# Layer 1 attention: the first two score products and choices of a step among the value products of the step before, three engines' programs unrolled

### Which function is being tuned?

```python
x2 = x                                   # what layer 0 leaves
h = layernorm(x2) * (1 + ca) + sa
q, k, v = h @ q_w.T + q_b, h @ k_w.T + k_b, h @ v_w.T + v_b
ph = mean of h from the start of its chunk of 32 rows up to the row
pk, pv = ph @ pk_w.T + pk_b, ph @ pv_w.T + pv_b
# of each row: scores with the row before, the 64 rows before, the phrase key
scores = q . k[t-64 .. t-1] / 16         # top 16 of them are kept
all_sc = [q . k[t-1], top 16 scores, q . pk[t-1]] / 16
w = softmax(all_sc)
out = w @ [v[t-1], v of the top 16, pv[t-1]]
x3 = x2 + ga * out
h3 = layernorm(x3) * (1 + cb) + sb       # and the logits of 12 experts
```

### What does the change do?

TensorE takes the first two score products of a step after the second of the four value products in the step before (`first_scores`). VectorE takes the first choice of the next step between the second and the third value tile, and the second choice after the last `finish`. ScalarE's exponentials move with them: those of tile 0 to the end of the step before, those of tile 1 to the step's start, and those of tile j + 2 behind the turned probabilities of tile j. ScalarE, GpSimd and VectorE get all 16 steps written out (`write_steps`); TensorE and the DMA queue keep the loop. The addition and multiplication of the modulation stay on VectorE. `choose` is the same function as before, moved out of `step`.

```diff
+def write_steps(step):
+
+    for it in range(ALL_STEPS):
+        step(it, it % 2, it // 2, it + 1 < ALL_STEPS, it + 2 < ALL_STEPS)
...
+                def first_scores(it, i):
+
+                    pe.wait_ge(wide_out, at((it + 1) * WIDE))
+                    score(it, i, 0)
+                    score(it, i, 1)
...
                 def step(it, i, r, front, norm):
 
-                    pe.wait_ge(wide_out, at((it + 1) * WIDE))
-                    score(it, i, 0)
-                    score(it, i, 1)
                     if front:
                         turn(it + 1, 1 - i)
                         wide(it + 1, 1 - i, 0)
...
                                 if n == 1 and not is_first(it):
                                     pe.wait_ge(logits_used, at(it))
                                 values(it + 1, n)
+                                if n == 1:
+                                    first_scores(it + 1, 1 - i)
...
+                first_scores(0, 0)
                 run_steps(pe, step)
...
                 def step(it, i, r, front, norm):
                     if front:
                         copy_turned(it + 1)
-                    exponents(it, 0)
+                    exponents(it, 1)
                     if front:
                         carry(it + 1, 1 - i)
                         copy_wide(it + 1, 1 - i, 0)
@@ -2243,8 +2252,8 @@
                     for j in range(NT):
                         act.wait_ge(probs_turned, at(it * NT + j + 1))
                         act.copy(probs_T[j % 2][:, :, :].rearrange("p c q -> p (c q)"), pt_ps[:, 0:2 * P]).then_inc(probs_T_ready, 1)
-                        if j + 1 < NT:
-                            exponents(it, j + 1)
+                        if j + 2 < NT:
+                            exponents(it, j + 2)
                         if j == 0 and not is_first(it):
                             root3(it - 1)
                         if front and j < NT - 1:
@@ -2254,6 +2263,8 @@
                             copy_h3(it - 1)
                         if norm and j == 2:
                             root(it + 2)
+                    if front:
+                        exponents(it + 1, 0)
 
...
+                exponents(0, 0)
+                write_steps(step)
...
-                run_steps(pool, step)
+                write_steps(step)
...
-                def take_values(seq, it, i):
-                    seq.done(vec.tensor_copy(v[i][:, 0, 0:DIM], v[1 - i][:, NT, 0:DIM]))
-                    seq.wait()
-                    for j in range(NT):
+                def take_values(seq, it, i, part):
+                    if part == 0:
+                        seq.done(vec.tensor_copy(v[i][:, 0, 0:DIM], v[1 - i][:, NT, 0:DIM]))
+                        seq.wait()
+                    for j in range(part * NT // 2, (part + 1) * NT // 2):
                         vec.wait_ge(v_done, at(it * NT + j + 1))
                         seq.tell(vec.tensor_tensor(v[i][:, 1 + j, :], v_ps[j % 2][:, :], row_bias[:, :], ALU.add), v_used, it * NT + j + 1)
...
+                def choose(it, j):
+
+                    i = j
+                    mask = band[:, bass.ds(it, 1), :].rearrange("p a c -> p (a c)") if j == 0 else band[:, 1, :]
+                    vec.wait_ge(scored, at(it * NT + j + 1))
+                    seq.done(vec.scalar_tensor_tensor(scores[i][:, :], sc_ps[j % 2][:, 0:SPAN], DIM ** -0.5, mask, ALU.mult, ALU.add))
...
                 def step(it, n, r, front, norm):
-
-
-                    start = (2 if front else 1) * NORM_STEPS + CARRY_STEPS
-                    seq = Chain(vec, order, start if is_first(it) else it * VEC_STEPS + start - SCALE_STEPS)
-                    seq.wait()
-
-                    def choose(j):
...
-                    choose(0)
-                    choose(1)
                     vec.wait_ge(x_in[n], at((r + 1) * 64))
                     before = not is_first(it)
                     for j in range(NT):
                         weigh(j)
                         if j + 2 < NT:
-                            choose(j + 2)
+                            choose(it, j + 2)
                         if norm and j == 2:
                             moments_of(seq, it + 2, n, r + 1)
...
                     if norm:
                         normalize(seq, it + 2, n)
                     if front:
-                        take_values(seq, it + 1, 1 - n)
+                        take_values(seq, it + 1, 1 - n, 0)
+                        choose(it + 1, 0)
+                        take_values(seq, it + 1, 1 - n, 1)
                     finish(NT - 1)
+                    if front:
+                        choose(it + 1, 1)
                     moments_of_x(seq, it, n)
-                    if norm and before:
-                        assert seq.steps == VEC_STEPS, seq.steps
...
-                take_values(seq, 0, 0)
-                run_steps(vec, step)
+                take_values(seq, 0, 0, 0)
+                take_values(seq, 0, 0, 1)
+                choose(0, 0)
+                choose(0, 1)
+                write_steps(step)
...
-                seq = Chain(vec, order, ALL_STEPS * VEC_STEPS - SCALE_STEPS)
-                vec.wait_ge(var3_ready, at(ALL_STEPS))
                 normalize_x(seq, last, 1)
                 take_logits(seq, last)
```

More of the change, by code:

```diff
@@ L1946, in build_window_attention @@
 def build_window_attention(nc, d, logits):
-    NORM_STEPS, CARRY_STEPS = 16, 1
-    MOMENT_STEPS, SCALE_STEPS = 10, 6
-    VEC_STEPS = 54 + MOMENT_STEPS + SCALE_STEPS
     WIDE = 8
@@ L2268, in _ @@
                     copy_wide(0, 0, n)
-                run_steps(act, step)
+                exponents(0, 0)
+                write_steps(step)
                 root3(ALL_STEPS - 1)
@@ L2338, in take_logits @@
                                                gate_b[:, :].unsqueeze(1).broadcast_to([P, NT, ALL_EXPERTS]), ALU.add), logits_used, it + 1)
-                def step(it, n, r, front, norm):
-                    start = (2 if front else 1) * NORM_STEPS + CARRY_STEPS
-                    seq = Chain(vec, order, start if is_first(it) else it * VEC_STEPS + start - SCALE_STEPS)
-                    seq.wait()
-                    def choose(j):
[L2349 to L2368, removed]
@@ new lines, in choose @@
+                def choose(it, j):
[3 more added lines that the diff above has]
+                    seq.done(vec.scalar_tensor_tensor(scores[i][:, :], sc_ps[j % 2][:, 0:SPAN], DIM ** -0.5, mask, ALU.mult, ALU.add))
+                    seq.tell(vec.tensor_scalar(one[i][:, PH:PH + 1], sc_ps[j % 2][:, SPAN:SPAN + 1], DIM ** -0.5, None, ALU.mult), sc_used, it * NT + j + 1)
+                    seq.wait()
+                    vec.sem_inc(passed, 1)
+                    seq.done(vec.max(top[i][:, 0, :], scores[i][:, :]))
+                    seq.wait()
+                    vec.sem_inc(passed, 1)
+                    seq.done(vec.match_replace(rest[i][:, 0, :], top[i][:, 0, :], scores[i][:, :], TAKEN))
+                    seq.wait()
+                    vec.sem_inc(passed, 1)
+                    seq.done(vec.max(top[i][:, 1, :], rest[i][:, 0, :]))
+                    seq.done(vec.tensor_tensor(one[i][:, MAX:MAX + 1], one[i][:, PH:PH + 1], top[i][:, 0, 0:1], ALU.max))
+                    seq.wait()
+                    seq.done(vec.tensor_scalar(one[i][:, MAX:MAX + 1], one[i][:, MAX:MAX + 1], -1.0, None, ALU.mult))
+                    seq.wait()
+                    vec.sem_inc(passed, 1)
+                    seq.tell(vec.match_replace(rest[i][:, 1, :], top[i][:, 1, :], rest[i][:, 0, :], TAKEN), rest_ready, it * NT + j + 1)
@@ L2423, in _ @@
                 normalize(seq, 0, 0)
-                assert seq.steps == NORM_STEPS, seq.steps
                 moments_of(seq, 1, 1, 0)
                 normalize(seq, 1, 1)
-                take_values(seq, 0, 0)
-                run_steps(vec, step)
+                take_values(seq, 0, 0, 0)
[3 more added lines that the diff above has]
+                write_steps(step)
                 last = ALL_STEPS - 1
-                seq = Chain(vec, order, ALL_STEPS * VEC_STEPS - SCALE_STEPS)
-                vec.wait_ge(var3_ready, at(ALL_STEPS))
                 normalize_x(seq, last, 1)
```

### Where does the old version spend its time?

One profiled execution on the slowest core, in us unless ns is written; L12 is line 12 of the kernel. 1 busy time (PEld: TensorE's weight loads), 2 busy tenths in 40 slices (PEclk: granted clock), 3 DMA queues, 4 the chain that ended last, 5 costly groups with the idle time before them and its releaser, 6 DMA issues. The chain is left out here.

```text
span 3493.6 us, 109335 instructions
## 1 busy us (share of the span) xinstructions
PE 2539.2 (73%) x42388; PEld 1878.3 (54%) x42388; DVE 2058.2 (59%) x5552; ACT 1338.1 (38%) x3189; POOL 890.0 (25%) x1201
## 2 busy tenths in 40 slices
PE   5988886358888847656576278877788348999990
PEld 2555554345555536542334255655556338999990
DVE  2387987846666635447203357777767584555557
ACT  3666674236666634424001034334444102222223
POOL 0222232115555531100000001111111005666660
PEclk8999996555555558777676589889889589999995
DMA  2457788854444445641595732212221422222218
GB/s 100 157 188 264 256 316 289 282 176 103 97 108 101 97 138 178 187 158 48 238 416 221 271 122 64 63 50 64 63 64 55 144 77 82 87 86 87 51 39 291
DMA packets 351523, 513.20 MB, mean 147 GB/s; under 512 B 119980, under 2 KB 270031, under 8 KB 345608
## 3 DMA queue, kind: packets, MB, share of 16 engines
q1 hardware_dynamic: 264616, 300.41, 26.1%
q0 software_dynamic: 67008, 175.87, 15.5%
q10 hardware_dynamic: 19744, 35.13, 2.7%
HBM read 319.51 MB, written 198.33 MB: 148 GB/s over the span
## 5 line engine op out<-in xcount | busy, mean ns | idle before, releaser
L1106 ACT ACTIVATE ss_write_ps<-ss_state,ss_gammas 128x64 f32<-128x64 f32 x1024 | 263.3, 303 | 195.9 <-DVE ss_state L1154 195.9
L2768 PE MATMUL se_up_ps<-se_xT,se_w 128*128 128x128 f32 x2176 | 267.7, 277 | 0.0
L477 PE MATMUL dc_rows_ps<-dc_weights,dc_hT 128*128 128x512 f32 x512 | 260.8, 634 | 6.4 <-ACT dc_rows L606 5.1
L2776 PE MATMUL se_y_ps<-se_w,se_aT 128*128 128x256 f32 x1088 | 257.2, 379 | 0.0
L2768 PEld LDWEIGHTS se_up_ps<-se_xT,se_w 128*128 128x128 f32 x2176 | 256.4, 194 | 0.1
L2833 DVE COPY se_w<-mx_weights 128x2048 f32 x136 | 167.5, 1232 | 145.0 <-issue 132.5
L2731 POOL DMA_INDIRECT scratch_picked<-se_y,se_give x136 | 200.2, 1472 | 70.5 <-issue 52.3
L1154 DVE TENSOR_TENSOR ss_state<-ss_write_ps,ss_block_mask 128x128 f32<-128x128 f32 x512 | 129.6, 291 | 135.0 <-PE ss_write_ps L1071 135.0
L1071 PE MATMUL ss_write_ps<-ss_solved,ss_k_rows 16*64 16x64 f32 x4096 | 180.6, 322 | 38.0 <-DVE ss_solved L1149 38.0
L2776 PEld LDWEIGHTS se_y_ps<-se_w,se_aT 128*128 128x128 f32 x1088 | 196.4, 190 | 21.1
L2725 POOL DMA_INDIRECT se_xs<-scratch_h,se_take x136 | 141.3, 1039 | 256.0 <-DVE se_take L2850 244.3
(11 more groups left out here) (364 smaller groups left out, 5655.6 us busy)
## 6 DMA issues: line engine op xcount, KB each, us to landing
ex_w<-in_w_all SPq DMA_DIRECT2D x64, 1024.0 KB, 21.0
scratch_rows<-dc_rows POOLq DMA_DIRECT2D x64, 512.0 KB, 6.1
scratch_vw<-dc_out POOLq DMA_DIRECT2D x64, 512.0 KB, 6.3
dc_c_rows<-scratch_rows SPq DMA_DIRECT2D x64, 384.0 KB, 5.7
ss_wq_rows<-scratch_vw SPq DMA_DIRECT2D x128, 128.0 KB, 2.3
scratch_picked<-wa_zeros ACTq DMA_DIRECT2D x32, 512.0 KB, 14.5
cb_y<-scratch_picked SPq DMA_DIRECT2D x32, 512.0 KB, 8.8
dc_x<-in_x SPq DMA_DIRECT2D x16, 512.0 KB, 5.2
```

Source lines behind the costliest of these rows:

```text
L477: mm = pe.matmul(to, hT[i][:, k, :], weights[:, k, columns], start=(k == 0), stop=(k == HALVES - 1), skip_group_check=True)
L1106: ins = act.activation(write_ps[b][:, k, 0:WIDTH], state[b][:, k, :], ACT.Copy, scale=gammas[i][:, b, k, c:c + 1])
L2768: mm = pe.matmul(up_ps[i % 2][:, c * P:(c + 1) * P], w[i % (2 * AHEAD)][:, k * DFF + c * P:k * DFF + (c + 1) * P], xT[i % 2][:, k, :], sta ...
L2776: mm = pe.matmul(y_ps[i % 2][:, 0:DIM], aT[i % 2][:, c, :], w[i % (2 * AHEAD)][:, HALVES * DFF + c * DIM:HALVES * DFF + (c + 1) * DIM], st ...
```

### What were the times without the change?

| | before |
|---|---|
| median time | 3483.39 us |
| profiled execution: time / span | 3495.82 / 3493.6 us |
| TensorE matmul busy | 2539.2 us (73%) |
| VectorE busy | 2058.2 us (59%) |
| ScalarE busy | 1338.1 us (38%) |
| GpSimd busy | 890.0 us (25%) |
| attention of layer 1, stretch 2348 to 2391 us of the span | matmul 35.62, VectorE 31.83, ScalarE 18.37 of 43 us; granted TensorE clock 0.92 |
| first and last choice of the attention | 2047.6 and 2730.5 us |

### Did it help?

About level: a run takes 0.45% less time than it did.

The changed kernel took 3468.12 us (median of 5 runs, 3466.07 to 3479.42) beside 3484.64 us for the kernel before (5 runs): a ratio of 0.9955, 95% interval 0.9943 to 0.9968, so faster by 0.45%. The forecast was 3457 us within 3438 to 3478.

A forecast was written before the change was run, and what follows sets the result against it. The prediction took VectorE's order of work as the bound, with TensorE next to it. From 3483.4 us it took 25 for edges and 5 for steps, giving 3453, then added back 4 for TensorE's clock: 3457 us, range 3438 to 3478.

The forecast's parts named there:

- The loop edges: VectorE's issue waits behind loop jumps go once unrolled; with a seventh edge and TensorE's slow restarts, 25 us gained.
- The moved choices: First choice fills VectorE's wait for the third value product, score products fill TensorE's idle time: 3 to 4 us a step.
- The late root: ScalarE's root comes behind choice 2's exponents; VectorE waits 2.5 us, giving back nearly all of the moved choice.
- the price of TensorE's clock: TensorE may run at its lower clock behind a longer wait for the second probabilities: 4 us taken back in all.
- a step keeps 0 to 1 us of the new order: Net of moved work and ScalarE's shifted order per step: 0 to 1 us kept, 5 us in 15 steps.
- The exponents of choice 3: On ScalarE, these exponents hold up the wide copies by about 0.9 us a step.
- The strongest way to the other side: Unrolled code stalls as often as edges did; later root with slow clock costs 1.4 us a step: 3504 us; slower, 0.08.

The follow-up runs named there:

- the fastest kernel of the study: Changed kernel with the root ahead of choice 2's exponents, expert products behind the third tile's value product, GpSimd's phrase product in two halves: 3402.0 us, ratio 0.9747.

### Why was the prediction right on the sum and off in its terms?

The kernel went from 3484.64 to 3468.12 us. The main cause: writing out the programs of VectorE, ScalarE and GpSimd took about 2.3 us off an average step of the attention, and the new order of work put 1.4 us back, because ScalarE's square root now comes too late. The written-out programs alone, in the old order, gave a ratio of 0.9897 to the kernel before, where the whole change gave 0.9955; the whole change with the root moved ahead again gave 0.9809.

The account, in the mean length of a step (one profiled execution of each of four kernels, 15 steps):

| from, to | step (us) | times 15 |
|---|---|---|
| before, to the three programs written out | 44.51 to 42.21 | -34.5 us |
| that, to the same with the root behind the exponents of choice 2 | 42.21 to 46.77 | +68.4 us |
| that, to the whole change (first two choices and score products moved) | 46.77 to 43.63 | -47.1 us |
| sum | 44.51 to 43.63 | -13.2 us |

The medians differ by 16.5 us, of which this stretch holds 13.2. The split holds in this sequence alone: in the loop the new order changed a step by -0.1 us (44.51 to 44.41), and writing that order's programs out then took 0.8 us off it.

**The loop edges.** The prediction put 25 us on seven edges, from the 4.07 us that VectorE waited on issue behind one. There were five such waits, of 4.07 to 4.93 us, together 22.3; the sixth of its list is 0.31 us long and no edge. The term was right in kind and, in the old order, 9.5 us too small: with the programs written out the steps between two edges got shorter too. Every second one went to 41.7 us from some 43.7, because the products of the last two value tiles took 3.72 us at full clock instead of 5.41. With VectorE's program alone written out the ratio was the same 0.9897, and the step 42.73 us: most of the gain is VectorE's. The Trainium skill ("Runtime: NRT & Kernel Launch", Instruction fetch mechanics) states that a taken branch whose target isn't in the fetched window makes the sequencer fetch it before going on. The wait on issue behind each jump back, and its absence once the code is straight, agree with it; no run here looked at the fetch itself.

**The moved choices.** Predicted: 3 to 4 us a step. Measured between two kernels that both have the late root: 3.1 us. Between two without it (old order written out, and the change with the root first) it was 2.1 us, 42.21 to 40.07. The wait for the third value product went from 34.9 to 0.6 us, and the slow products behind it went too, as forecast: the last two value tiles took 5.4 us in 11 of 15 steps before and in one after, 3.72 us in the others.

**The late root.** The prediction saw it in the diff: ScalarE would wait for choice 2, take three exponentials, load a table and take the root, and VectorE would wait 2.5 us where it had waited for nothing. Measured: 2.65 us in a step, 40.0 us in all. With the one statement moved back ahead of the exponents the kernel took 3421.63 us, a ratio of 0.9809.

**The step that failed is the price of TensorE's clock.** The prediction allowed 4 us in the whole kernel for TensorE, "which may run at its lower clock behind a longer wait for the second probabilities". Take one step of the changed kernel: TensorE waited 4.51 us there, the granted clock was 0.50 (1.2 GHz) behind the wait, and eight wide products took 5.94 us instead of 3.60; they took 5.17 to 6.23 us in 13 of 15 steps. With the late root alone put into the written-out old order, a step grew by 4.56 us, of which VectorE's wait for the root is 2.65. The other 1.9 us, 29 in 15 steps, go with slower products: those wide ones took 5.30 us for 3.60, and the last two value tiles ran slow in 13 steps instead of 8. With useless products in TensorE's wait, and the root as late as ever, the wide products took 3.60 us again and a step 1.12 us less (ratio 0.9893). So the forecast that a step keeps 0 to 1 us of the new order was wrong: it loses 1.4. That is 21 us lost where, with the allowance, 1 us of gain was forecast.

The larger gain at the edges covered 9.5 of these 22 us. The sum came out 11 us too low and inside the range, in part by luck: two errors of opposite sign.

The Trainium skill ("TensorE: Matmul & The Clock Gate", What's actually happening) has it that "the default state is throttled, and activity releases the throttle". The two stretches above, 0.50 behind a wait and 1.00 where useless products filled that wait, agree. The kernel before had the slow products too, in the first group of wide products (4.3 to 5.8 us in 14 of 15 steps) and not in the second. The change moved them more than it added them.

**The exponents of choice 3** were to hold up the wide copies by 0.9 us. In the fastest kernel of the study, moving them back behind two of those copies gained nothing (ratio 0.9776 beside 0.9747). It was not tried in the changed kernel itself, so there the term is not shown either way.

**The strongest way to the other side**, 3504 us with code stalls as frequent as the edges, did not happen: no wait on issue of VectorE in the attention was longer than 0.3 us. But its other half, the late root with the slow clock at 1.4 us a step, is what was measured for the new order in written-out programs. With the programs left in the loop, the new order alone gave a ratio of 0.9982, next to nothing.

**What stays open.** Why the new order costs 1.4 us a step written out and nothing in the loop. In the loop its waits at the edges are 6 us less in all (16.2 for 22.6). The other 16 us or so of the difference weren't separated.

### What carries over to other kernels?

When work is moved ahead, follow what stood behind it in each in-order engine: here a 0.2 us root behind three exponentials delayed VectorE by 2.65 us and lengthened the step by 4.6 in the old order, the rest through slower products of TensorE. Price a new TensorE wait twice, as a wait and as slower products behind it, and ask if those products are on the path: filling one wait with useless work gained 1.1 us a step; filling an earlier one lost 0.7 us a step in the profiled execution, with the kernel's time unchanged. And measure the parts of a change apart: the written-out programs alone gave twice the gain of the whole, and with one statement moved the whole gave four times its gain.

### What did the runs show of the hardware?

- VectorE and GpSimd block each other. VectorE's multiply of 128x256 with two SBUF tensors took 0.48 us alone, 2.02 us beside a GpSimd product of 2.35 us and 0.93 us beside one of 1.26 us, and ended each time about 0.3 us behind it. The multiply just ahead of it, which reads one of its tensors from PSUM, kept its 0.48 us. The other way round, in the kernel with the root first, a GpSimd product of 128x192 took 1.47 us instead of 0.59 when it started 0.20 us into a multiplication of 1.23 us on VectorE, and ended 0.4 us behind it (rows below). The Trainium skill ("SBUF — State Buffer", SBUF: two separate sides) calls the pair of ports that the two engines share "an exclusive lock, not a bandwidth split"; the traces agree. A wait of VectorE may thus be sheltering GpSimd's work: shortening it from 4.05 to 1.98 us gave 3 us in the whole kernel, and 16 more once the product was split.

```profile
2330.96 1.23 DVE L2344 TENSOR_TENSOR wa_h<-wa_h,wa_mod 128x1024 f32<-128x1024 f32 x1
2331.16 1.47 POOL L2300 TENSOR_TENSOR wa_exps<-wa_exps,wa_nears 128x192 f32<-128x192 f32 x1 [6.22 <-ACT wa_one L2242]
```

- Work put into one wait of TensorE can move the low clock to the next. With five useless products ahead of the first probabilities the clock was 1.00 there, and behind a wait of 2.18 us that followed it was 0.68 on average, with products of 5.19 instead of 3.60 us. In the other case the net was a gain: useless products in the second wait kept the clock at 1.00 behind it, and the first group of wide products was slow in 11 steps instead of 5.
- Loading a table took 1.28 us, and the root started right behind it (2358.35 to 2359.64).
